# Decoder layer on one core: residuals of the norms added by TensorE in PSUM, router logits from composed weights, expert rows summed by diagonal products, and a new placement of the steps

**Trace summary.** One profiled execution on the slowest core, in us unless ns is written; L12 is line 12 of the kernel. 1 busy time (PEld: TensorE's weight loads), 2 busy tenths in 40 slices (PEclk: granted clock), 3 DMA queues, 4 the chain that ended last, 5 costly groups with the idle time before them and its releaser, 6 DMA issues.

```text
span 284.1 us, 4297 instructions
## 1 busy us (share of the span) xinstructions
PE 178.3 (63%) x1286; PEld 99.1 (35%) x1288; DVE 184.8 (65%) x427; ACT 172.3 (61%) x629; POOL 143.9 (51%) x160
## 2 busy tenths in 40 slices
PE   3644237296777587778787877776121899999000
PEld 3332115142232242323233324223121788888000
DVE  5799779589989499898788686774351122222053
ACT  2754124878899499899969978995020153342053
POOL 1798785959379566651362233300605024546453
PEclk9995555759999889999799987989855799999855
DMA  4433347930168645234101100000101511000142
GB/s 120 125 103 49 90 114 213 262 84 1 31 135 231 188 121 150 75 59 96 53 19 30 47 13 25 3 0 2 37 0 40 149 45 32 25 29 32 47 126 74
DMA packets 44158, 21.87 MB, mean 77 GB/s; under 512 B 19402, under 2 KB 41040, under 8 KB 44136
## 3 DMA queue, kind: packets, MB, share of 16 engines
q1 hardware_dynamic: 42552, 19.30, 26.3%
q0 software_dynamic: 1152, 2.11, 2.2%
q10 hardware_dynamic: 432, 0.20, 0.3%
HBM read 9.78 MB, written 5.79 MB: 55 GB/s over the span
## 4 chain that ended last, share of the span: by engine, by line
PE 19%; issue 10%; ACT 7%; POOL 6%; DVE 5%; DMA 4%; SPq 0%; POOLq 0%; ACTq 0%; DVEq 0%
ACT cE L1048 6%; PE cS L942 3%; PE oC L833 3%; PE gB L942 3%; POOL xs_d L683 3%; PE oC L958 3%; PE gB L958 2%; PE cS L819 2%; DMA cE<-xs_d 1%; PE cS L933 1%; POOL cV L669 1%; DMA cE<-yg_d 1%; DMA xs_d<-x,slot 1%; DMA yg_d<-ys,row_of 1%; DVE xT_sb L1330 1%
## 5 line engine op out<-in xcount | busy, mean ns | idle before, releaser
L1048 ACT ACTIVATE cE<-cS,cmx 128x256 f32<-128x256 f32 x256 | 119.3, 541 | 17.8 <-DVE cmx L1258 14.7
L1258 DVE TENSOR_REDUCE cmx<-cS 128x2 f32<-128x512 f32 x128 | 82.6, 682 | 18.2 <-PE cS L819 17.5
L819 PE MATMUL cS<-cQ,cK 128*128 128x256 bf16 x256 | 52.4, 302 | 32.4 <-ACT cE L1048 26.4
L1048 ACT ACTIVATION_READ_ACCUMULATOR cE<-cS,cmx 128x1 f32 x256 | 70.1, 274 | 0.0
L833 PE MATMUL oC<-cE,cV 128*32 128x256 f32 x512 | 43.3, 431 | 3.5 <-POOL cV L669 2.9
L819 PEld LDWEIGHTS cS<-cQ,cK 128*128 128x128 bf16 x256 | 17.9, 103 | 73.4 <-ACT cE L1048 64.6
L496 POOL TENSOR_TENSOR prod<-sP,qkv 128x1024 f32<-128x1024 f32 x14 | 34.6, 2482 | 8.0 <-ACT sP L1034 7.3
L744 POOL DMA_INDIRECT yg_d<-ys,row_of x20 | 19.4, 972 | 29.7 <-DVE ys L1315 27.0
L488 POOL TENSOR_TENSOR prod<-qkv 128x1024 f32<-128x1024 f32 x12 | 28.6, 2404 | 8.2 <-ACT qkv L1028 8.2
L683 POOL DMA_INDIRECT xs_d<-x,slot x16 | 16.1, 1007 | 25.0 <-DVE slot L1175 21.3
L669 POOL TENSOR_TENSOR cV<-vOne,crec 128x72 f32<-128x72 f32 x32 | 9.5, 322 | 33.3 <-DVE crec L1183 33.3
(11 more groups left out here) (135 smaller groups left out, 314.4 us busy)
## 6 DMA issues: line engine op xcount, KB each, us to landing
cK<-parts SPq DMA_DIRECT2D x64, 64.0 KB
fc<-c_fc SPq DMA_DIRECT2D x8, 256.0 KB, 4.3
pj<-c_proj SPq DMA_DIRECT2D x8, 256.0 KB, 3.7
cQ<-parts SPq DMA_DIRECT2D x29, 64.0 KB, 2.1
xs_d<-zrow SPq DMA_DIRECT2D x4, 322.5 KB, 4.6
cE<-xs_d SPq DMA_DIRECT2D x8, 129.0 KB
cT_sb<-ctxT SPq DMA_DIRECT2D x4, 256.0 KB, 4.0
yg_d<-zrow SPq DMA_DIRECT2D x4, 256.0 KB, 3.1
```

The lines of the kernel that those rows point to most:

```text
L819: last = mm(cS[n % BANKS][:, hf * S:(hf + 1) * S], cK[:, b % 2, j % 2, x, lt * P:(lt + 1) * P], cQ[:, b % 2, x, :], start=True, stop=True)
L1048: ins = A(cE[:, g % 2, h, :], cS[n % BANKS][:, hf * S:(hf + 1) * S], ACT.Exp, bias=cmx[:, g % 2, hf, j:j + 1], accum_out=csum[:, g % 2, h: ...
L1258: V.tensor_reduce(out=cmx[:, g % 2, :, j], in_=cS[n % BANKS][:, :].rearrange("p (a t) -> p a t", a=2), axis=AX.X, op=ALU.max, negate=True) ...
```

**Old kernel.**

| What | Value |
|---|---|
| time, median of 3 | 284.34 us (282.15 to 284.6) |
| profiled execution | 285.87 us, span 284.1 us |
| PE busy | 178.3 us (63%) |
| DVE busy | 184.8 us (65%) |
| ACT busy | 172.3 us (61%) |
| POOL busy | 143.9 us (51%) |
| mean granted TensorE clock | 0.84 |

**Reference program.**

```python
x = _layernorm(x + _L0_attn_ref(x, Wq, Wk, Wv, Wo, bo))        # attention of the reference, + bo
x = _layernorm(x + _L0_xattn_ref(x, ctx, ctx, Wq, Wk, Wv, Wo)) # softmax over the queries (axis=2)
x = _layernorm(x + _L0_ffn_ref(x, w_g, c_fc, c_proj))          # 8 experts, top 2, capacity 320
...
logits = xt @ w_g
top_v, top_i = jax.lax.top_k(logits, TOP_K)
...
exp_mask = exp_mask * (exp_rank < cap).astype(jnp.int32)
exp_weights = exp_mask.astype(x.dtype) * probs[None]
...
h = jax.nn.gelu(jnp.einsum('ecd,edf->ecf', exp_batches, c_fc), approximate=False)
exp_out = jnp.einsum('ecf,efd->ecd', h, c_proj)
out = cb_weight.reshape(T, N_EXP * cap) @ exp_out.reshape(N_EXP * cap, d)
```

**Modification.**

- The residuals of the first and second norm (and the bias of the first) enter the PSUM bank of the output projection as further matmuls, with the identity as a factor. The norms' statistics and normalisation read PSUM directly; `pre`, `x_sb`, GpSimd's bias addition and VectorE's residual additions go. All eight normalisations are VectorE's (steps N6 and C6); before, six of them were GpSimd's.
- The router's logits come as 8 more columns of the second output projection, from `centre @ w_g` and `Wo` times it (made once, W1 and W2). They are not divided by the row's deviation; `dz` is multiplied by `rstd` later. Steps C9 and C10 (transpose, copy, product, copy) go. The choice of experts no longer needs the normed rows; the scatter does.
- Expert rows are laid out two adjacent slots to a partition, so that the loads are 8 and not 12; the gather by token is 4 loads, by two engines, and not 8.
- The weighted sum of the expert rows and the residual is made by TensorE in 8 PSUM banks, with diagonal matrices of the weights (made by ScalarE ahead of the experts' GELUs). ScalarE's scaling, GpSimd's addition and VectorE's multiply-add go. 22 idle products hold TensorE busy behind the last expert; the warm-up ahead of the experts is 5 products and not 10.
- The tables of all engines are new. There is no `last_norm` any more: the last batch's steps stand in unit 127. Of batch 2, C5, R and their followers stand there too.

```diff
-    WARM = 10
-    LAG = 2
+    WARM = 5
+    HOLD = 22
...
-        109: [("C5", 2, 0)], 113: [("rc", 13, 0)], 123: [("rc", 14, 0)], 127: [("rc", 15, 0), ("R", 2, 0),
-        ("R2", 2, 0)],
...
+        118: [("R2", 1, 0)], 121: [("rc", 14, 0)], 122: [("C6", 1, 0)], 126: [("C2", 2, 0)], 127: [("rc", 15, 0),
+        ("C5", 2, 0), ("R", 2, 0), ("C6", 2, 0), ("R2", 2, 0), ("C2", 3, 0), ("R", 3, 0), ("C5", 3, 0), ("R2", 3, 0),
+        ("C6", 3, 0)],
...
-        ("sv", 7, 0), ("so", 3, 1), ("sv", 8, 0), ("R2", 0, 0), ("sv", 9, 0), ("N5", 3, 0), ("sv", 10, 0),
-        ("C5", 1, 0), ("sv", 11, 0), ("R2", 1, 0), ("sv", 12, 0), ("C5", 2, 0), ("sv", 13, 0), ("sv", 14, 0),
-        ("sv", 15, 0), ("R2", 2, 0)],
...
+        ("sv", 9, 0), ("sv", 10, 0), ("sv", 11, 0), ("sv", 12, 0), ("sv", 13, 0), ("R2", 0, 0), ("C5", 1, 0),
+        ("sv", 14, 0), ("R2", 1, 0), ("sv", 15, 0), ("C5", 2, 0), ("R2", 2, 0), ("C5", 3, 0), ("R2", 3, 0)],
...
+        127: [("C4", 2, 0), ("pv2", 14, 3), ("C5", 2, 0), ("pv2", 15, 0), ("pv2", 15, 1), ("pv2", 15, 2),
+        ("pv2", 15, 3), ("R", 2, 0), ("C2", 3, 0), ("C4", 3, 0), ("C5", 3, 0), ("R", 3, 0)],
...
             if kind == "N10":
-                return split, PARTS * (split_no("cq", b) + 1)
-            return {"C2": a_done, "N4": at_done[0], "C4": at_done[1], "N5": pre_done[0], "C5": pre_done[1],
-                    "N9": xt_done[0], "C9": xt_done[1], "C10": log_done, "R": rank_read}[kind], b + 1
+                return [(split, PARTS * (split_no("cq", b) + 1))]
+            if kind == "N5":
+                return [(ln_done[0], QT * (b + 1))]
+            if kind == "C5":
+                return [(ln_done[1], QT * (b + 1)), (log_done, b + 1)]
+            return [({"W1": wg_done, "W2": wog_done, "C2": a_done, "N4": at_done[0], "C4": at_done[1],
+                      "N9": xt_done, "R": rank_read}[kind], b + 1)]
 
...
@@ -462,14 +472,13 @@
             elif k in ("N4", "C4"):
                 a = "NC".index(k[0])
                 copy(aT[:, a, :], g[:, 0:S]).then_inc(at_done[a], 1)
-            elif k in ("N9", "C9"):
-                a = "NC".index(k[0])
-                if k == "N9" and b >= 1:
-                    await_use(eng, "N10", b - 1)
-                copy((x1T, x2T)[a][:, :], g[:, 0:S], (CROSS_SCALE, 1.0)[a]).then_inc(xt_done[a], 1)
-            elif k == "C10":
-                copy(logits[:, b * QT:(b + 1) * QT, :].rearrange("p q e -> p (q e)"), g[:, 0:QT * E]
-                     ).then_inc(log_done, 1)
+            elif k == "N9":
+                copy(x1T[:, b, :], g[:, 0:S]).then_inc(xt_done, 1)
+            elif k == "W1":
+                copy(resid[:, D:D + E], g[:, P:P + E])
+                copy(cwo_rows[:, :], g[:, 0:P]).then_inc(wg_done, 1)
+            elif k == "W2":
+                copy(cwo[:, D:D + E], g[:, 0:E]).then_inc(wog_done, 1)
...
+        def gather(eng, g):
+
+            if g < 2:
+                eng.wait_ge(ys_out[0], 16 * 2 * (E // 2))
+                eng.wait_ge(ys_out[1], 16 * 3 * (E // 2))
+            n = TOPK * GT
+            eng.dma_start(yg[:, g * n:(g + 1) * n, :].rearrange("p r d -> p (r d)"),
+                          yg_d.rearrange("(p g r) d -> g p (r d)", p=P, g=GROUPS)[g]).then_inc(gath[g], 16)
+
...
@@ -580,24 +597,17 @@
             for b in range(B):
                 sp.wait_ge(scat[b], 16 * TOPK * QT)
             for e in range(0, E, 2):
-                for s in range(2):
-                    first = (e + s) * CAP
-                    sp.dma_start(xs[:, e // 2, 2 * s:2 * s + 2, :],
-                                 xs_d[first:first + MAIN, :].rearrange("(c p) d -> p c d", p=P)
-                                 ).then_inc(xs_in[e // 2], 16)
-                    if s == 0:
-                        rest_ = xs_d[e * CAP:(e + 2) * CAP, :].rearrange("(e r) d -> e r d", e=2)[:, MAIN:CAP, :]
-                        sp.dma_start(xs[:, e // 2, 4, :], rest_).then_inc(xs_in[e // 2], 16)
-
-            sp.wait_ge(ys_out[0], 16 * 2 * (E // 2))
-            sp.wait_ge(ys_out[1], 16 * 3 * (E // 2))
+                rows_ = xs_d[e * CAP:(e + 2) * CAP, :].rearrange("(s r) d -> s r d", s=2)
+                sp.dma_start(xs[:, e // 2, 0:4, :].rearrange("p (s c) d -> p s (c d)", s=2),
+                             rows_[:, 0:MAIN, :].rearrange("s (p c) d -> p s (c d)", c=2)).then_inc(xs_in[e // 2], 16)
+                sp.dma_start(xs[:, e // 2, 4, :], rows_[:, MAIN:CAP, :]).then_inc(xs_in[e // 2], 16)
+
+            gather(sp, 0)
+            gather(sp, 2)
             for g in range(GROUPS):
-                for k in range(TOPK):
-                    c = k * TT + g * GT
-                    sp.dma_start(yg[:, c:c + GT, :], yg_d[c * P:(c + GT) * P, :]
-                                 .rearrange("(t p) d -> p t d", p=P)).then_inc(gath[g], 16)
-            for g in range(GROUPS):
-                sp.wait_ge(f_ln, g + 1)
+                sp.wait_ge(f_ln[1], g + 1)
+                if g == GROUPS - 1:
+                    sp.wait_ge(f_ln[0], 1)
...
@@ -672,6 +676,7 @@
             def scatter(b):
 
                 pool.wait_ge(slot_done, b + 1)
+                pool.wait_ge(ln_done[1], QT * (b + 1))
                 if b == 0:
                     pool.wait_ge(xs_zero, 16 * 2 * ZEROS)
...
@@ -697,25 +702,8 @@
                         divided(b, n)
                     elif k in ("qk", "pv"):
                         product(pool, nc.gpsimd, k, b, n)
-                    elif k == "xb":
-                        pool.wait_ge(res_in[0], 32)
-                        if b >= 1:
-                            pool.wait_ge(res_in[b], 16)
-                        pool.tensor_tensor(out=x_sb[:, b, :, :], in0=x_sb[:, b, :, :],
-                                           in1=bo[:, :].unsqueeze(1).to_broadcast([P, QT, D]), op=ALU.add
-                                           ).then_inc(bias_added, 1)
-                    elif k == "N5":
-                        power(0, b)
-                        if (0, b) in APPLY_BY_DVE:
-                            pool.wait_ge(ln_done[0], QT * (b + 1))
-                        else:
-                            normalise(0, b)
-                    elif k == "C5":
-                        power(1, b)
-                        if (1, b) in APPLY_BY_DVE:
-                            pool.wait_ge(ln_done[1], QT * (b + 1))
-                        else:
-                            normalise(1, b)
+                    elif k in ("N5", "C5"):
+                        power("NC".index(k[0]), b)
 
             pool.wait_ge(pads, 2)
...
@@ -746,20 +736,15 @@
                         in_=ys[:, s, c, :], in_offset=None, bounds_check=TOPK * T - 1, oob_is_err=False
                     ).then_inc(ys_out[s], 16)
 
-            for g in range(GROUPS + LAG):
-                if g < GROUPS:
-                    ts = slice(g * GT, (g + 1) * GT)
-                    pool.wait_ge(f_weighed, g + 1)
-                    pool.tensor_tensor(out=res[:, ts, :], in0=yg[:, ts, :], in1=x2[:, ts, 0:D], op=ALU.add
-                                       ).then_inc(f_first, 1)
-                if g >= LAG:
-                    ts = slice((g - LAG) * GT, (g - LAG + 1) * GT)
-                    pool.wait_ge(f_vare, g - LAG + 1)
-                    pool.tensor_tensor(out=frstd[:, ts], in0=fvare[:, ts], in1=half[:, 0:GT], op=ALU.pow
-                                       ).then_inc(f_rstd, 1)
-                    pool.wait_ge(f_rstd, g - LAG + 1)
-                    pool.tensor_tensor(out=fshift[:, ts], in0=fneg[:, ts], in1=frstd[:, ts], op=ALU.mult
-                                       ).then_inc(f_shift, 1)
+            for g in range(GROUPS):
+                ts = slice(g * GT, (g + 1) * GT)
+                pool.wait_ge(f_vare, g + 1)
+                pool.tensor_tensor(out=frstd[:, ts], in0=fvare[:, ts], in1=half[:, 0:GT], op=ALU.pow
+                                   ).then_inc(f_rstd, 1)
+                pool.wait_ge(f_rstd, g + 1)
+                pool.wait_ge(f_neg, g + 1)
+                pool.tensor_tensor(out=fshift[:, ts], in0=fneg[:, ts], in1=frstd[:, ts], op=ALU.mult
+                                   ).then_inc(f_shift, 1)
 
 
...
+                if kind == "W1":
+                    pe.wait_ge(w_in, 16 * 3)
+                    nc.tensor.transpose(g[:, 0:P], cwo[:, 0:D], ident)
+                    last = mm(g[:, P:P + E], centre[:, :], wg[:, :], start=True, stop=True)
+                elif kind == "W2":
+                    pe.wait_ge(wg_done, 1)
+                    last = mm(g[:, 0:E], cwo_rows[:, :], resid[:, D:D + E], start=True, stop=True)
+                elif kind == "A":
                     pe.wait_ge(x_in[b], 16)
...
-                elif k == "5":
+                        last = nc.tensor.transpose(g[:, q * P:(q + 1) * P], aN[:, a, q, :], ident)
+                elif kind == "N5":
                     g = begin(kind, b)
-                    pe.wait_ge(w_in, 16 * 4)
-                    pe.wait_ge(at_done[a], b + 1)
```

(214 more changed lines are left out.)

101 lines of the change are left out of this document (36 added, 65 removed), and 128 rows, old and new, of tables (ACT_STEPS, DVE_STEPS, PE_STEPS, POOL_STEPS).

**Effect.** New time over old: 0.9426, so faster.

| What | Before | After |
|---|---|---|
| time, median | 283.97 us (4 runs, 282.15 to 284.6) | 267.19 us (4 runs, 266.29 to 269.18) |
| profiled execution, span | 285.87 us, 284.1 us | 266.29 us, 264.2 us |
| mean granted TensorE clock | 0.84 | 0.897 |
| PE, DVE, ACT, POOL busy | 178.3, 184.8, 172.3, 143.9 us | 184.3, 181.8, 171.8, 129.0 us |

The ratio is 0.9426, with a 95% interval of 0.938 to 0.9472: 16.8 us less. Hardly any engine but GpSimd got less work; the kernel lost waiting time.

What follows compares the result with a forecast made beforehand. ScalarE was taken to pace the loop, with one serial chain from last norm to final norm setting the end. Savings 5 + 1 + 2.5 + 2.5 - 0.5 = 10.5 us gave 273.8 us, range 267 to 281 us.

Steps and rivals of the forecast that it cites:

- The loop: Loop over the units: ScalarE loses six copies, 2.5 us; new places and removed additions may save 1 us; 2.5 us counted in all.
- Placement: Loop: late VectorE steps hold shared PSUM banks, scores stall, batch 2 routes late; ends near 288 us; slower by over 1%: 0.05.
- The last batch's norm and routing: Behind the loop: the choice runs under batch 2's scatter, power to scatter about 3 us instead of 8, saving 5 us.
- The fewer loads of expert rows: Between scatter and experts: the smaller number of loads of expert rows should give 1 us, as an estimate.
- the residual products: Ahead of the last expert: these products on TensorE cost 0.5 us.
- The end (gather, weighted sum, last norm): After the experts: TensorE's 16 products and shorter VectorE groups, with a shorter queue of gathers, save 2.5 us.

**Why the prediction was right in the direction and too small in the size.**

The prediction said 273.8 us, with a range of 267 to 281 us; the kernel takes 267.2 us, just inside the range's lower end, 16.8 us less than before where 10.5 were summed.

The main cause of the 16.8 us is the loop over 128 units, and in it the new places of the steps, which pay only together with the new operations. In the profiled executions the loop fell from 148.0 to 135.5 us, while ScalarE, which paces it, lost only 1.3 us of work; its idle time fell from 16.2 to 5.1 us. (These two executions differ by 3 us more than the medians, so the loop's share of the 16.8 us is, as an estimate from the stages, 9 to 12.5 us.) With the operations of before in the new places (two batches' routers moved behind the loop) the loop took 138.6 us with 8.2 us idle; with the new operations in the old places it took 152.3 us with 21.1 us idle. So the places are worth 9.4 us in the loop with the old operations, about 1.5 us of which is ScalarE work that left the loop with the routers, and 16.8 us with the new ones.

Neither half made the kernel faster. The new operations in the old places took 287.9 us, where the kernel before took 282.8 in the same set of runs: among other things, the residual and bias products, 1.66 us ahead of one norm's projection, lengthened ScalarE's wait behind it from 2.82 to 4.49 us. The old operations in the new places took 291.5 us (before: 283.3), since the routers that stand behind the loop put more there than the loop gave: from its end to the first scatter of the last batch it took 32.8 us where the kernel before takes 18.1 and the changed kernel 12.4.

Point by point:

- **The loop was counted at 2.5 us and gave 12.5: this is the term that was mis-sized.** The prediction summed the copies that leave ScalarE, 2.5 us, and gave the new places 1 us as a guess. ScalarE's work in fact fell by 1.3 us. The idle time stood in the same groups of the trace: ScalarE's exponentials had 17.8 us of idle before them, 5.7 of it ahead of the loop and two waits in it 2.5 and 2.8 us long, and one of its copies waited 3.2 us more. The step that failed was to cost a new schedule by the work it removes, not by the waits it may remove.
- **Placement was named as the way to a slower kernel**, by banks held too long and a late router of batch 2. It went the other way. Batch 2's projection and norm do stand behind the loop now, but its first scatter starts 5.1 us after the loop's end in both kernels, and that of the last batch came 5.7 us earlier. The stalled scores did come where the new operations stood in the old places, at 287.9 us; the stretch looked at shows longer products on TensorE as the cause, and whether banks held too long had a part there stays open.
- **The last batch's norm and routing: 5 us forecast, 5.7 measured** (18.1 to 12.4 us), by the mechanism that was given. The choice reads its logits beside the projection and runs under the scatter of batch 2. With the choice put back behind the normed rows this stage took 15.4 us: 3.1 us are the overlap, and the other 2.6 us go with the transpose, copies and product that are gone. The new operations in the old places gave the same 12.4 us.
- **The fewer loads of expert rows: 1 us forecast, 0.3 measured** (from the last scatter's issue to the first transpose 7.4 us before, 7.1 after), and even that was lost again in slower transposes. Not forecast was TensorE at 1.2 GHz there, behind a warm-up of 10 passes and 2.10 us of idle time: the first four passes of the experts took 2.50 us instead of 1.34. From the first scatter of expert results to the last one, where the residual products were to cost 0.5 us, it is 0.2 us more. So the stage lost 1.4 us where a gain of 0.5 was summed.
- **The end (gather, weighted sum, last norm): 2.5 us forecast, 2.9 measured.** From the weighing to the last normalisation 3.8 us went (9.9 to 6.1), and the larger gathers gave 0.9 back. That rests on TensorE being at 2.4 GHz there: without the 22 idle products its passes took 421 ns and not 275, and the stage 2.7 us more.

The rival explanation for the loop is the clock, whose mean in it rose from 0.90 to 0.98. Over the first 14 reciprocals the old operations in the new places took 122.9 us at a granted clock of 0.90, where the kernel before took 132.9 us at 0.90 as well. So a higher clock isn't needed for some 10 us of difference, about 1.2 us of which is less ScalarE work in the stretch; that TensorE and VectorE had 5.5 and 4.5 us less to do in it, as batch 2's second norm had moved out, belongs to the new places. With the new operations no run holds the clock still: 152.3 us came at 0.90 and 135.5 at 0.98, and how much of these 16.8 us is the clock stays open. So does how much of the last 3.1 us, from 138.6 to 135.5, is the clock, the shorter steps or chance: one and the same loop took 133.3 to 138.4 us in three profiles.

It also stays open which single places matter. Moving one chain alone, the first norm of batch 2 by 3 to 5 units, cut the wait that it aimed at from 3.20 to 0.71 us and brought 4.26 and 1.56 us in the steps behind: 287.6 us against 283.3. Between this one chain and the whole table nothing was tried.

The Trainium skill, Perfetto Trace Analysis, section Optimization Strategy, says to "find the gaps between slices on that engine" and what blocks them. The trace agrees: the gaps on ScalarE in the loop shrank by 11.1 us, from 16.2, its work by only 1.3.

**What to carry to other kernels.**

When a change comes with a new static schedule on in-order engines, cost it by the idle time of the pacing engine inside the loop: with the work that leaves the loop, that is the most that the loop can give, and each gap's releaser tells which queue stood still. Then add what the moved steps cost behind the loop. Reordering is worth testing apart from the operations, both ways: here the new operations in the old places lost 1.8%, the old ones in the new places lost 3.1%, and both together won 5.7%. Behind the loop, look for a decision that waits for data which only its consumer needs; here 3.1 us came from choosing experts before the rows were normed.
